# Identity-times-identity matmuls in the waits of the matmul engine, in a two-layer decoder kernel

## The chip, the cores and the metric

The kernel runs on one core of one Trainium2 chip. Its engines are PE (TensorE, matrix products, with its weight loads shown apart as PEld), DVE (VectorE), ACT (ScalarE), POOL (GpSimd) and SP, which issues the DMAs. The metric is device time in microseconds (us), as the median of several runs. One further execution of the program was recorded by the profiler, and all rows below come from it.

## The reference

The input x has 32 sequences of 56 tokens with 256 features, and a context of 32 x 1500 x 64. Two layers follow, each with three sub-blocks, and each sub-block is added to x and layer-normalised:

```
x = _layernorm(x + _L0_attn_ref(x, ...))    # selective scan, 96 channels, 16 states
x = _layernorm(x + _L0_xattn_ref(x, ctx))   # 16 heads against 1500 context keys
x = _layernorm(x + _L0_ffn_ref(x, ...))     # gated feed-forward, 704 wide
x = _layernorm(x + _L1_attn_ref(x, ...))    # causal attention, two query sets
x = _layernorm(x + _L1_xattn_ref(x, ctx))   # causal attention on the context's head
x = _layernorm(x + _L1_ffn_ref(x, ...))     # 32 experts, 8 per token, + a shared one
```

The scan is `x = dA_t * x + dBu_t; y = einsum('bdn,bn->bd', x, C_t)` over time. The last block scores 32 experts for each token (`logits = x @ router_w`), keeps 4 of 8 groups and then 8 experts, and sums their gated outputs with the weights. All of it is in float32.

## The kernel before

Each engine has a program of its own, written by hand, and the engines meet at semaphores: `wait_ge` holds an engine until a count is reached, and `then_inc` raises a count when an instruction is done. There is no scheduler. Work on one engine runs in the order in which it is written. The 1792 tokens are 16 tiles of 112 tokens (two sequences) and four chunks of 448. The partial sums of PE lie in one tensor `ps` of 8 banks.

The stages follow one another, with `norm(k)` between them: DVE computes the layer norm's statistics (lines 520 to 530) and then normalises the 16 tiles one after the other (line 535). For each tile PE makes two transposes with `ident` (line 1395), and for each pair of tiles ACT copies the result to `x_feat` (line 878). Two banks are used in turn, so PE can be a pair ahead of ACT. The next stage's matmuls wait for `x_feat`.

The scan stage (line 593 and 597 on DVE) goes over 16 states. For each state DVE scans 1792 columns into `m_h`, multiplies it by `m_cc`, and raises `m_hc`. PE then adds the state to banks 0 to 3 in `add_state` (line 1426): four matmuls with the identity, 448 columns each. `m_h` has two buffers, so the scan of state n waits for `add_state(n-2)` through `m_ymm`. After the last state ACT copies `m_y` out of the banks tile by tile, PE multiplies each with `m_out` (line 1441), and DVE adds the result to `x_tok` (lines 510 and 513).

The cross-attention stage begins on PE with `key_transposes(0, 0)` (line 1515), which waits for POOL to make the rotated keys (`b_one`, then `b_kvt`). `row_scores` (line 1529) feeds 24 maxima on DVE (line 665).

In the last block PE computes the router's scores (line 1820, 32 matmuls of 32 columns), ACT takes their exponential, and DVE chooses the experts in a long chain of small steps (lines 800 to 839) which ends with `r_sel`. PE transposes the weights (line 1867), ACT copies them to `r_wt` (`r_te`), and SP stores them and loads them back spread over the partitions (`e_tw`). The first two experts' `gate_up` (line 1835) need none of this. The first `down` (line 1846) needs it all. From there the four chunks run over 34 experts each.

Of the kernel before, what the change touches and what calls it, by code (L numbers as in the profile page):

```python
# [80 lines left out]
def build(nc, a, out, stages=6):  # L81
# [3 lines left out]
    def sb(name, shape, dt=F32):  # L85
        size = int(np.prod(shape[1:])) * (2 if dt == BF16 else 4)
        size = (size + 63) // 64 * 64
        h = nc.alloc_sbuf_tensor_at(name, shape, dt, offset=cursor[0])
        cursor[0] += size
        return h  # L90
# [8 lines left out]
    ps = nc.alloc_psum_tensor("ps", [128, 8, 512], F32)  # L99
# [4 lines left out]
    ident = sb("ident", [128, 128])  # L104
# [1272 lines left out]
    def _(pe):  # L1377
        mm = nc.tensor.matmul

        def take_waits():  # L1380


            pe.sem_inc(pe_passed.sem, 1)

        def norm(k):
            if k == stages:
                return
            for t in range(NT):
                pe.wait_ge(xn_rdy.sem, xn_rdy.at(k * NT + t + 1))
                if t >= 4 or k:  # L1390
                    pe.wait_ge(xt_rdy.sem, xt_rdy.at(k * NT + t - t % 2 - 2))
                for q in range(KD):
                    src = xn[:, t % 2, 128 * q:128 * q + 128] if k == 0 else x_tok[:, t, 128 * q:128 * q + 128]
                    at = TILE * (2 * q + t % 2)
                    ins = nc.tensor.transpose(ps[:, XT[t // 2 % 2], at:at + TILE], src, ident[0:TILE, 0:TILE])
                ins.then_inc(xt_mm.sem, 1)

        pe.wait_ge(c_ld.sem, c_ld.at(48))
        norm(0)


        pe.wait_ge(w_ld[0].sem, w_ld[0].at(9 * 16))
        for c in range(NCH):
            pe.wait_ge(xt_rdy.sem, xt_rdy.at(TPC * (c + 1)))
            for k in range(KD):
                ins = mm(ps[0:DI, c, 0:CHUNK], m_in[:, k, :], x_feat[:, k, CHUNK * c:CHUNK * c + CHUNK],
                         start=k == 0, stop=k == KD - 1)
# [3 lines left out]
        for c in range(NCH):  # L1411
            mm(ps[0:DTR + 2 * NS, c, 0:CHUNK], m_xp[:], m_u[:, CHUNK * c:CHUNK * c + CHUNK],
               start=True, stop=True).then_inc(m_mm.sem, 1)
        for c in range(NCH):
            pe.wait_ge(m_dbc_ev.sem, m_dbc_ev.at(c + 1))
            mm(ps[0:DI, 4 + c, 0:CHUNK], m_dt[:], m_dbc[0:DTR, CHUNK * c:CHUNK * c + CHUNK],
               start=True, stop=True).then_inc(m_mm.sem, 1)
        pe.wait_ge(m_silu.sem, m_silu.at(2))
        for c in range(NCH):
            mm(ps[0:DI, c, 0:CHUNK], ident[0:DI, 0:DI], m_ud[:, CHUNK * c:CHUNK * c + CHUNK],  # L1420
               start=True, stop=False, skip_group_check=True)

        def add_state(n, j, last):
            pe.wait_ge(m_hc.sem, m_hc.at(n + 1))
            for c in range(NCH):
                ins = mm(ps[0:DI, c, 0:CHUNK], ident[0:DI, 0:DI], m_h[:, j, CHUNK * c:CHUNK * c + CHUNK],  # L1426
                         start=False, stop=last, skip_group_check=True)
            ins.then_inc(m_ymm.sem, 1)

        with pe.Fori(0, NS // 2 - 1) as i:  # L1430
            for j in range(2):
                add_state(2 * i + j, j, False)
        add_state(NS - 2, 0, False)
        add_state(NS - 1, 1, True)
        pe.wait_ge(m_dl.sem, m_dl.at(2))
        with pe.Fori(0, NT // 2) as i:
            for j in range(2):
                t = 2 * i + j
                pe.wait_ge(m_yev.sem, m_yev.at(t + 1))
                pe.wait_ge(tail_used.sem, tail_used.at(t - 1))  # L1440
                mm(ps[0:TILE, TAIL[j], 0:D], m_y[:, j, :], m_out[:], start=True, stop=True).then_inc(tail_rdy.sem, 1)
        norm(1)
        if stages < 2:
            return
# [61 lines left out]
        def key_transposes(nb, nj):  # L1506
            pe.wait_ge(b_kvt.sem, b_kvt.at(nb + 1))
            if not (isinstance(nb, int) and nb <= 2):
                pe.wait_ge(b_nrm.sem, b_nrm.at(nb - 2))
            if not (isinstance(nb, int) and nb == 0):  # L1510
                pe.wait_ge(b_row.sem, b_row.at(2 * nb))
            take_waits()
            for r in range(3):
                for q in range(4):
                    ins = nc.tensor.transpose(ps[0:DC, r, KP * q:KP * q + KP], b_kv[:, nj, 4 * r + q, :],
                                              ident[0:KP, 0:KP])
                ins.then_inc(b_rmm.sem, 1)
# [60 lines left out]
        def spread(b):  # L1578

            pe.wait_ge(b_rcp.sem, b_rcp.at(b + 1))  # L1580
            for e in range(2):
                ins = mm(ps[:, 0, QUART * e:QUART * e + QUART], b_sel[:, e, :], b_rec[:], start=True, stop=True)
            ins.then_inc(b_spr.sem, 1)

        def sequence(b, j, nb, first=False):


            for u in range(STEPS):
# [14 lines left out]
                if u == 5 and not first:  # L1603
                    spread(b - 1)

        pe.wait_ge(b_one.sem, b_one.at(2))
        key_transposes(0, 0)
        row_scores(0, 0, range(24))
# [18 lines left out]
        for t in range(NT):  # L1627
            if t == NT - 1:
                pe.wait_ge(b_nrm.sem, b_nrm.at(NSEQ))
            project(t)  # L1630
        norm(2)
        if stages < 3:
            return
# [4 lines left out]
        with pe.Fori(0, NCH) as c:  # L1638
# [12 lines left out]
            for s in range(TPC):  # L1651
                pe.wait_ge(tail_used.sem, tail_used.at(2 * NT + TPC * c + s - 1))
                for b in range(FB):
                    m = 128 if b < 5 else 64
                    ins = mm(ps[0:TILE, TAIL[s % 2], 0:D], f_h[0:m, b, TILE * s:TILE * s + TILE], f_d[0:m, b, :],
                             start=b == 0, stop=b == FB - 1)
# [161 lines left out]
        for t in range(NT):  # L1818
            for k in range(KD):
                ins = mm(ps[0:TILE, 4, NE * t:NE * t + NE], x_feat[:, k, TILE * t:TILE * t + TILE], r_w[:, k, :],  # L1820
                         start=k == 0, stop=k == KD - 1)
        ins.then_inc(r_mm.sem, 1)

        def gate_up(c, e, j):

            u = NEX * c + e
            pe.wait_ge(e_gul.sem, e_gul.at(u + 1))
            pe.wait_ge(e_sl.sem, e_sl.at(u - 1))
            pe.wait_ge(e_upr.sem, e_upr.at(u - 1))
            for w in range(2):  # L1830
                cols = [slice(D * w + 128 * k, D * w + 128 * k + 128) for k in range(KD)]
                parts = [(m[:, j, cols[k]], x[:, k, bass.ds(CHUNK * c, CHUNK)]) for k in range(KD)
                         for m, x in ((e_guhi, e_xhi), (e_guhi, e_xlo), (e_gulo, e_xhi))]
                for n, (m, x) in enumerate(parts):
                    ins = mm(ps[:, 2 * w + j, 0:CHUNK], m, x, start=n == 0, stop=n == len(parts) - 1)  # L1835
            ins.then_inc(e_gu.sem, 1)
# [21 lines left out]
                    ins.then_inc(tail_rdy.sem, 2)  # L1858


        pe.wait_ge(e_xl.sem, e_xl.at(1))
        gate_up(0, 0, 0)
        gate_up(0, 1, 1)
        pe.wait_ge(r_sel.sem, r_sel.at(1))
        for c in range(NCH):
            for s in range(TPC):
# [5 lines left out]
        def chunk(c, last):  # L1872

            down(c, 0, 0, first=True)
            gate_up(c, 2, 0)
            with pe.Fori(0, NEX // 4 - 1) as i:
                for e in range(1, 5):
                    down(c, 4 * i + e, e % 2)
                    gate_up(c, 4 * i + e + 2, e % 2)
            for e in range(NEX - 5, NEX - 1):  # L1880
                down(c, e, e % 2)
                if e + 2 < NEX:
                    gate_up(c, e + 2, e % 2)
            if not last:
                gate_up(c + 1, 0, 0)
            down(c, NEX - 1, 1, last=True)
            if not last:
                gate_up(c + 1, 1, 1)
            turn_outputs(c)

        pe.wait_ge(r_te.sem, r_te.at(NCH))
        pe.wait_ge(e_xl.sem, e_xl.at(NCH))
        with pe.Fori(0, NCH - 1) as c:
            chunk(c, False)
        chunk(NCH - 1, True)
# [72 lines left out]
```

## Time and profile before

| what | value |
|---|---|
| median of 3 runs | 2939.71 us (2936.46 to 2942.05) |
| the profiled execution's own time | 2928.26 us |
| its span in the trace | 2926.4 us |
| mean granted clock of PE, as a share of the full one | 0.938 |
| PE busy | 2624.7 us, 90% of the span |
| DVE / POOL / ACT busy | 1688.8 / 1434.0 / 1238.2 us |

The profiled execution is 1.86 us longer than its span, which is what lies around it. A row of the trace gives the start, the time from the first record's start to the last one's end, the engine and line, the output and the inputs, shapes, the number of records, and in brackets how long the engine had stood idle before and what ended that. A float32 matmul makes two records: four matmuls of line 1426 are `x8`. A granted clock of 1.00 is 2.4 GHz and 0.50 is 1.2 GHz, and a value between the two is a stretch with both.

### The profile page before, as it was taken

What the parts mean: (1) busy time and instruction counts of PE and PEld (TensorE: products, weight loads), DVE (VectorE), ACT (ScalarE), POOL (GpSimd) and SP (SyncE); (2) the same over time, 40 slices, a digit from 0 to 9 for tenths busy, and PEclk for the clock granted to TensorE, in tenths of its full rate; (3) what the DMA queues carried; (4) which work ended last, traced back from release to release, by engine and by line L of the source; (5) the groups of instructions that cost most, each with busy time, mean ns of one, the idle gap of its engine ahead of it and who ended that gap; (6) DMA issues with size and microseconds to landing.
All of it is one profiled execution on the core that took longest, in us unless ns stands there. A gap on an engine that the chain in (4) does not pass through costs nothing. (4 is left out here: it accounts for less than half of the span.)

```text
span 2926.4 us, 54489 instructions
## 1 busy us (share of the span) xinstructions
PE 2624.7 (90%) x17640; PEld 1761.8 (60%) x17640; DVE 1688.8 (58%) x2614; ACT 1238.2 (42%) x2354; POOL 1434.0 (49%) x1203
## 2 busy tenths in 40 slices
PE   4257999899999999999999999899988859999997
PEld 1013666555555555555555564577756648888887
DVE  3997666555555555555555322366645466666665
ACT  3112111245555555555555411244334436666654
POOL 0452555545666665666665400144435346665664
PEclk8567999889999999999999999999979879999998
DMA  2352000000000000000000010000000026555554
GB/s 70 85 151 55 26 25 25 24 9 11 10 12 14 10 10 10 10 12 14 10 10 11 15 51 0 2 1 0 0 2 0 9 77 168 153 169 150 166 161 134
DMA packets 88650, 137.19 MB, mean 47 GB/s; under 512 B 14789, under 2 KB 63285, under 8 KB 88598
## 3 DMA queue, kind: packets, MB, share of 16 engines
q1 hardware_dynamic: 88598, 136.49, 16.6%
q8 instruction: 33, 0.54, 0.1%
q14 instruction: 19, 0.16, 0.0%
HBM read 134.14 MB, written 2.31 MB: 47 GB/s over the span
## 5 line engine op out<-in xcount | busy, mean ns | idle before, releaser
L990 ACT ACTIVATE b_pt<-ps 125x448 f32<-125x448 f32 x768 | 399.9, 545 | 515.3 <-PE ps L1549 493.0
L1253 POOL TENSOR_TENSOR b_sum<-b_pt 125x448 f32<-125x448 f32 x384 | 431.2, 1143 | 266.6 <-PE ps L1574 245.5
L665 DVE TENSOR_REDUCE b_mx<-ps 112x1 f32<-112x500 f32 x768 | 460.7, 668 | 147.0 <-PE ps L1529 147.0
L1565 PE MATMUL ps<-b_pt,b_kvr 125*64 125x448 f32 x1536 | 331.0, 552 | 0.4 <-ACT q_ctx L878 0.4
L1547 PE MATMUL ps<-q_all,b_khi 128*125 (+1 forms) x768 | 300.2, 391 | 0.6 <-ACT b_q L980 0.6
L1529 PE MATMUL ps<-b_khi,b_q 96*112 96x500 f32 x768 | 291.9, 424 | 2.8 <-DVE b_klo L659 2.8
L1549 PE MATMUL ps<-b_q,b_klo 128*125 128x448 f32 x768 | 281.4, 366 | 0.0
L1359 POOL TENSOR_TENSOR e_gulo<-e_wgu,e_guhi 128x512 fp32r<-128x512 f32 x136 | 191.9, 1412 | 171.5 <-ACT e_guhi L878 169.9
L1835 PE MATMUL ps<-e_xhi,e_guhi 128*128 (+1 forms) x544 | 201.3, 370 | 10.4 <-issue 10.4
L1835 PE MATMUL ps<-e_xhi,e_gulo 128*128 (+1 forms) x544 | 201.0, 369 | 0.0
L1835 PE MATMUL ps<-e_xlo,e_guhi 128*128 (+1 forms) x544 | 200.4, 368 | 0.0
L1317 POOL TENSOR_TENSOR n_km<-n_kf,n_hm 128x448 f32<-128x448 f32 x128 | 115.7, 934 | 162.3 <-ACT n_kf L878 162.3
L1565 PEld LDWEIGHTS ps<-b_pt,b_kvr 125*64 125x64 f32 x1536 | 93.2, 136 | 152.0 <-issue 117.3
L1529 PEld LDWEIGHTS ps<-b_khi,b_q 96*112 96x112 f32 x768 | 128.3, 177 | 88.8 <-issue 34.1
L854 DVE TENSOR_TENSOR e_hlo<-e_h,e_hhi 128x448 fp32r<-128x448 f32 x136 | 128.0, 941 | 87.8 <-ACT e_hhi L878 87.8
L637 DVE TENSOR_TENSOR a_prod<-ps,a_rope 96x448 f32<-96x448 f32 x256 | 141.7, 613 | 62.3 <-PE ps L1474 62.3
L1426 PE MATMUL ps<-m_h,ident 96*96 96x448 f32 x128 | 80.8, 798 | 104.6 <-DVE m_h L597 104.6
L1364 POOL TENSOR_TENSOR e_dlo<-e_wd,e_dhi 128x256 fp32r<-128x256 f32 x136 | 145.0, 1067 | 51.9 <-ACT e_dhi L878 51.9
L1547 PEld LDWEIGHTS ps<-q_all,b_khi 128*125 128x125 f32 x768 | 143.9, 187 | 40.6 <-issue 19.0
L1211 POOL TENSOR_TENSOR a_rot<-a_prod 96x448 f32<-96x448 f32 x64 | 73.3, 1146 | 183.1 <-DVE a_prod L637 183.1
L1549 PEld LDWEIGHTS ps<-b_q,b_klo 128*125 128x125 f32 x768 | 144.5, 188 | 21.9
L1200 POOL TENSOR_TENSOR m_dbu<-m_du,m_bb 96x1792 f32<-96x1792 f32 x16 | 83.0, 5193 | 150.3 <-DVE m_du L586 90.2
(243 smaller groups left out, 5177.4 us busy)
## 6 DMA issues: line engine op xcount, KB each, us to landing
e_wgu<-in_W_exp SPq DMA_DIRECT2D x136, 256.0 KB, 2.7
e_tw<-route_rows SPq DMA_DIRECT2D x136, 224.0 KB, 3.4
e_wd<-in_W_exp SPq DMA_DIRECT2D x136, 128.0 KB, 2.5
b_kv<-in_ctx SPq DMA_DIRECT2D x32, 375.0 KB
m_bb<-bc_rows SPq DMA_DIRECT2D x16, 672.0 KB, 6.6
m_cc<-bc_rows SPq DMA_DIRECT2D x16, 672.0 KB, 4.6
a_wq<-in_Wq SPq DMA_DIRECT2D x16, 128.0 KB, 2.1
a_wo<-in_Wo_T SPq DMA_DIRECT2D x16, 128.0 KB, 2.1
```

The costliest lines, as they stand in the source:

```text
L637: ins = v.tensor_tensor(a_prod[:, q, k, :].rearrange("p (b s) -> p b s", s=S), ps[0:HALFQ, 2 * q + half, 0:CHUNK].rearrange("p (b s) -> p ...
L665: v.tensor_reduce(b_mx3[:, j, k // 3, k % 3:k % 3 + 1], ps[0:TILE, k % 3, 0:4 * KP], AX.X, ALU.max).then_inc(b_mxd.sem, 1)
L854: v.tensor_tensor(e_hlo[:, j, :], e_h[:, j, :], e_hhi[:, j, :].bitcast(F32), ALU.subtract).then_inc(e_hl.sem, 1)
L990: nc.scalar.activation(b_pt[:, c % 4, CHUNK * g:CHUNK * g + CHUNK], ps[0:KP, 3 + (2 * c + g) % 3, 0:CHUNK], ACT.Exp).then_inc(b_exp.sem, 1)
L1253: ins = p.tensor_tensor(b_sum[:, half], b_pt[:, 2 * u % 4, half], b_pt[:, 2 * u % 4 + 1, half], ALU.add)
L1359: p.tensor_tensor(e_gulo[:, j, :], e_wgu[:, j, :], e_guhi[:, j, :].bitcast(F32), ALU.subtract).then_inc(e_gul.sem, 1)
L1364: p.tensor_tensor(e_dlo[:, j, :], e_wd[:, j, :], e_dhi[:, j, :].bitcast(F32), ALU.subtract).then_inc(e_dl.sem, 1)
L1529: mm(ps[0:TILE, r, 0:4 * KP], b_q[0:MROW, nj, TILE * i:TILE * i + TILE], b_khi[0:MROW, nj, 4 * KP * r:4 * KP * r + 4 * KP], start=True, st ...
L1547: mm(bank, b_khi[:, j, KP * c:KP * c + KP], q_all[:, :, bass.ds(S * b, S)].rearrange("p (i g) s -> p g i s", g=2)[:, g, :, :], start=True, ...
L1549: mm(bank, b_klo[:, j, KP * c:KP * c + KP], b_q[:, j, CHUNK * g:CHUNK * g + CHUNK], start=False, stop=True).then_inc(b_st.sem, 1)
L1565: ins = mm(ps[64 * g:64 * g + 64, 6, 0:CHUNK], b_kvr[:, c, :], b_pt[:, c % 4, CHUNK * g:CHUNK * g + CHUNK], start=c == 0, stop=c == KC - 1 ...
L1835: ins = mm(ps[:, 2 * w + j, 0:CHUNK], m, x, start=n == 0, stop=n == len(parts) - 1)
```

## The change

A function `keep_clock(n, bank)` issues n matmuls of the 128 x 128 identity with itself into a bank whose contents nobody reads at that time. It waits for nothing and signals nothing. It is called in six kinds of places on PE, and no other engine's program changes:

```
+        def keep_clock(n, bank):
+            for _ in range(n):
+                mm(ps[:, bank, 0:128], ident[:], ident[:], start=True, stop=True)
...
         def norm(k):
             if k == stages:
                 return
+            if k:
+                keep_clock(14, 0 if k < 4 else 3)
             for t in range(NT):
                 pe.wait_ge(xn_rdy.sem, xn_rdy.at(k * NT + t + 1))
...
             ins.then_inc(m_ymm.sem, 1)
+            keep_clock(20, 7)
...
+        keep_clock(40, 0)
         pe.wait_ge(b_one.sem, b_one.at(2))
         key_transposes(0, 0)
...
+        keep_clock(40, 7)
         pe.wait_ge(e_xl.sem, e_xl.at(1))
         gate_up(0, 0, 0)
         gate_up(0, 1, 1)
+        keep_clock(50, 7)
         pe.wait_ge(r_sel.sem, r_sel.at(1))
...
         pe.wait_ge(r_te.sem, r_te.at(NCH))
         pe.wait_ge(e_xl.sem, e_xl.at(NCH))
+        keep_clock(45, 7)
         with pe.Fori(0, NCH - 1) as c:
             chunk(c, False)
```

In the scan, PE's rows before were these: a loop over the states but the last two, the last two, and the loop of the products with `m_out`.

```order
L1426 MATMUL ps<-m_h,ident 96x448 x4
L1424 REGISTER_ALU
L1426 MATMUL ps<-m_h,ident 96x448 x4
L1430 REGISTER_ALU
L1430 COMPARE_AND_BRANCH
L1426 MATMUL ps<-m_h,ident 96x448 x8
L1436 UNCONDITIONAL_BRANCH
L1436 ISA
L1441 MATMUL ps<-m_out,m_y 112x256
```

After the change the same place of PE's program reads as follows (line 1388 is `keep_clock`, 1433 is `add_state`, 1449 the product with `m_out`).

```order
L1388 MATMUL ps<-ident 128x128 x20
L1438 REGISTER_ALU
L1438 COMPARE_AND_BRANCH
L1433 MATMUL ps<-m_h,ident 96x448 x4
L1388 MATMUL ps<-ident 128x128 x20
L1433 MATMUL ps<-m_h,ident 96x448 x4
L1388 MATMUL ps<-ident 128x128 x20
L1444 UNCONDITIONAL_BRANCH
L1444 ISA
L1449 MATMUL ps<-m_out,m_y 112x256
```

Twenty extra matmuls stand behind every state, the last one too, where the next row is the first product with `m_out`. In front of each later `norm` there are 14 (here the one that follows the scan's products).

```order
L1449 MATMUL ps<-m_out,m_y 112x256
L1444 REGISTER_ALU
L1444 COMPARE_AND_BRANCH
L1388 MATMUL ps<-ident 128x128 x14
L1402 MATMUL ps<-ident,x_tok 128x112 x32
```

The 14 stand ahead of the first wait for a normalised tile, where before the transposes came straight after the loop.

## Rows read from the trace of the kernel before

**Rows 1.** Page, 40 slices of the span: PE's busy tenths and granted clock.

```profile
PE   4257999899999999999999999899988859999997
PEclk8567999889999999999999999999979879999998
```

**Rows 2.** Timeline, end of the scan: start, length, engine, line, operands, count, idle before.

```profile
172.89 6.29 PE L1426 MATMUL ps<-m_h,ident 96*96 96x448 f32 x8 [3.34 <-DVE m_h L597]
...
240.42 5.35 PE L1426 MATMUL ps<-m_h,ident 96*96 96x448 f32 x8 [4.63 <-DVE m_h L597]
...
246.28 3.25 PE L1426 MATMUL ps<-m_h,ident 96*96 96x448 f32 x8 [0.50 <-DVE m_h L597]
...
250.13 1.12 PE L1441 MATMUL ps<-m_out,m_y 96*112 96x256 f32 x4 [0.60 <-ACT m_y L878]
```

**Rows 3.** Timeline, DVE: the second scan of the 16 and the last.

```profile
108.76 3.88 DVE L593 TENSOR_TENSOR_SCAN m_h<-m_da,m_dbu 96x1792 f32<-96x1792 f32 x1
...
240.29 3.88 DVE L593 TENSOR_TENSOR_SCAN m_h<-m_da,m_dbu 96x1792 f32<-96x1792 f32 x1
```

**Rows 4.** Timeline, PE: products with 128 weight columns, back to back.

```profile
1882.07 2.01 PE L1669 MATMUL ps<-x_feat,n_w 128*128 128x112 f32 x16 [0.89 <-ACT x_feat L878]
1883.92 1.06 PE L1681 MATMUL ps<-x_feat,n_w 128*128 128x112 f32 x8
```

**Rows 5.** Windows: length, busy us (records) of PE, PEld, DVE, ACT, POOL; clock; DMA.

```profile
172.00:180.00 8.00, 6.29 (x8) 2.09 (x8) 8.00 (x2) 0.66 (x1) 4.66 (x1) 0.50 0.67 172
```

**Rows 6.** Timeline, three of five layer norms: first transposes, one DVE row, last copies.

```profile
268.59 4.14 PE L1395 MATMUL ps<-ident,x_tok 112*128 112x112 f32 x20 [3.24 <-DVE x_tok L535]
...
274.92 0.54 ACT L878 ACTIVATE x_feat<-ps 128x448 f32<-128x448 f32 x1 [0.20 <-PE ps L1395]
...
1735.91 5.26 DVE L535 TENSOR_SCALAR x_tok<-x_tok,ln_mean,ln_rstd 112x256 f32<-112x256 f32 x16
1736.38 4.14 PE L1395 MATMUL ps<-ident,x_tok 112*128 112x112 f32 x20 [3.78 <-DVE x_tok L535]
...
1742.70 0.54 ACT L878 ACTIVATE x_feat<-ps 128x448 f32<-128x448 f32 x1 [0.18 <-PE ps L1395]
...
2321.42 7.05 PE L1395 MATMUL ps<-ident,x_tok 112*128 112x112 f32 x32 [2.96 <-DVE x_tok L535]
...
2328.57 0.54 ACT L878 ACTIVATE x_feat<-ps 128x448 f32<-128x448 f32 x1 [0.20 <-PE ps L1395]
```

**Rows 7.** Windows at the norms' starts and within the first (columns as in 5).

```profile
264.00:266.00 2.00, 1.35 (x4) 0.45 (x2) 1.63 (x5) 1.08 (x1) 0.00 (x0) 0.50 0.00 0
...
272.00:274.00 2.00, 1.75 (x13) 1.18 (x12) 1.38 (x5) 1.52 (x3) 0.00 (x0) 1.00 0.00 0
...
2142.00:2144.00 2.00, 1.04 (x3) 0.29 (x1) 0.86 (x3) 0.23 (x1) 0.00 (x0) 0.50 0.00 0
...
2318.00:2320.00 2.00, 0.47 (x3) 0.05 (x1) 1.39 (x7) 0.59 (x1) 0.00 (x0) 1.00 0.00 0
```

**Rows 8.** Timeline, start of the cross-attention: first transposes, the 24 maxima on DVE.

```profile
573.78 2.68 PE L1515 MATMUL ps<-ident,b_kv 125*64 125x125 f32 x12 [9.71 <-POOL b_kv L1230]
...
579.01 14.12 DVE L665 TENSOR_REDUCE b_mx<-ps 112x1 f32<-112x500 f32 x24
```

**Rows 9.** Timeline, the choice of experts and the first expert's second half.

```profile
2329.26 12.13 PE L1820 MATMUL ps<-r_w,x_feat 128*112 128x32 f32 x64 [0.79 <-ACT x_feat L878]
...
2351.82 0.71 PE L1835 MATMUL ps<-e_xhi,e_guhi 128*128 128x448 f32 x1 [10.43 <-issue]
...
2371.60 3.16 PE L1867 MATMUL ps<-ident,r_m 112*32 112x112 f32 x16 [12.06 <-DVE r_m L839]
...
2387.94 1.11 PE L1846 MATMUL ps<-e_hhi,e_dhi 128*128 128x448 f32 x2 [13.18 <-ACT e_hhi L878]
...
2391.24 0.58 ACT L878 ACTIVATE e_hhi<-e_h 128x448 fp32r<-128x448 f32 x1 [1.87 <-DVE e_h L852]
...
2393.39 0.57 PE L1846 MATMUL ps<-e_hhi,e_dhi 128*128 128x448 f32 x2
```

More of the change, by code:

```diff
@@ L1383, in take_waits, with keep_clock @@
             pe.sem_inc(pe_passed.sem, 1)
+        def keep_clock(n, bank):
+            for _ in range(n):
+                mm(ps[:, bank, 0:128], ident[:], ident[:], start=True, stop=True)
         def norm(k):
@@ L1387, in norm @@
                 return
+            if k:
+                keep_clock(14, 0 if k < 4 else 3)
             for t in range(NT):
@@ L1428, in add_state @@
             ins.then_inc(m_ymm.sem, 1)
+            keep_clock(20, 7)
         with pe.Fori(0, NS // 2 - 1) as i:
@@ L1604, in sequence @@
                     spread(b - 1)
+        keep_clock(40, 0)
         pe.wait_ge(b_one.sem, b_one.at(2))
@@ L1858, in turn_outputs @@
                     ins.then_inc(tail_rdy.sem, 2)
+        keep_clock(40, 7)
         pe.wait_ge(e_xl.sem, e_xl.at(1))
@@ L1863, in _ @@
         gate_up(0, 1, 1)
+        keep_clock(50, 7)
         pe.wait_ge(r_sel.sem, r_sel.at(1))
@@ L1892, in _ @@
         pe.wait_ge(e_xl.sem, e_xl.at(NCH))
+        keep_clock(45, 7)
         with pe.Fori(0, NCH - 1) as c:
```

## The prediction

> **What bounds the kernel now.** I read the slices of the page first, then the timeline of PE around each place at which the change puts matmuls, and the granted clock in windows there. The slices [rows 1] show PE full in most of the span, with holes in three kinds of places: the first ten per cent (the scan stage), the slices with a layer norm, and the slices around the choice of experts. The clock is low in the same slices. In the long middle part PE is full at the full clock and the change adds nothing there. So the sum is made place by place, and in each the question is which engine PE waits for, and whether PE is late when it is released.
>
> In the scan DVE sets the pace. Its scans start 131.5 us apart from the second to the sixteenth [rows 3], 14 periods of 9.4 us. PE's four matmuls for a state take 6.3 us at the low clock and 3.25 us at the high one [rows 2, 5], so PE has some 3 to 6 us to spare in each period. In a norm PE waits for the first tile that DVE normalises, 2.96 to 3.78 us [rows 6]. Ahead of the cross-attention it waits 9.7 us for POOL [rows 8], and in the choice of experts for DVE and then for loads, 10.4, 12.1 and 13.2 us [rows 9].
>
> **What one extra matmul costs.** The trace has no 128 x 128 float32 product with itself. The nearest rows have 128 weight columns and 112 moving ones: 16 records start 1.85 us ahead of the next line's, 0.116 us each [rows 4], so two records are 0.23 us at the high clock. Scaling the 448-column records (3.25 us for 8 [rows 2]) to 128 columns also gives 0.23. At the low clock the router's records take 12.13/64 = 0.19 us with 112 weight columns [rows 9], 0.217 with 128, so 0.43 us. The same scaling of 6.29 us gives 0.45. I take 0.23 and 0.43. In sets: 14 are 3.2 us or 6.0, 20 are 4.6 or 8.6, 40 are 9.2 or 17.2, 45 are 10.4, 50 are 11.5. Where a set begins at the low clock I let the clock rise after 3.4 us: in the first norm the transposes began at 268.6 at the low clock and ran at 1.00 from 272 on [rows 6, 7]. Then 14 take 4.8 us and 40 take 10.8.
>
> **The scan.** At the high clock a state and its 20 matmuls take 3.0 + 4.6 = 7.6 us, under the 9.4 us of DVE. A late `add_state` only hurts when the scan two states on finds its buffer taken, and in the trace each `add_state` has a whole further period for that. So the 15 inner sets hide behind DVE, and speeding `add_state` up gains nothing either. If that cover were gone, each 0.1 us over 9.4 would cost 1.6 us over 16 states. The end is another matter. The last two states are ready at 240.42 and 246.28, and the first product with `m_out` started at 250.13 [rows 2]. Now PE has 3.0 + 4.6 + 3.0 + 4.6 = 15.2 us to do from 240.42, so that product starts at 255.6 instead. What is queued behind the last 20 matmuls is this product, and ACT, DVE and the whole next norm wait for it; the sixteen products after it go on at DVE's pace as before. **Cost 5.5 us**, from 4.8 (0.21 us a matmul) to 9.4 (the first of the two at the low clock, and dearer matmuls).
>
> **The five norms.** Where PE comes in at the high clock, 14 matmuls (3.2 us) fit in the wait: 3.78 us after the cross-attention, 2.96 us after the last attention (0.2 us late). Then the transposes start at the high clock and DVE's 5.26 us for 16 tiles set the pace, with some 1.2 us behind it for the last transposes and the copy. After the cross-attention the last copy ends at 1742.3 and not at 1743.24, a gain of 0.9; in the last norm at 2327.5 and not 2329.11, a gain of 1.6, as there all 32 transposes ran at the low clock [rows 6]. The norm after the feed-forward lies between the two (I take 1.3). Together **3.8 us gained**.
>
> Two norms begin at the low clock: after the scan, and after the causal attention (0.50 in both [rows 7]; the second repeats the first's pattern, with a wait of 2.96 us). There 14 matmuls take 4.8 us (6.0 if the clock does not rise) against a wait of 3.24, so the first transpose is 1.6 to 2.8 us late. From first transpose to last copy the trace has 6.87 us [rows 6]; at the high clock I estimate 6.1, eight pairs at 0.68 and the two ends. So the loss is 0.8 to 2.0, I take 1.2, and 1.4 for the second. **Cost 2.6 us.** A cover of 3.24 us is thus too short here for what is put under it.
>
> The row at 272 to 274 us is told once more here, since a rule speaks against these gains: the clock is 1.00 while PE does nothing but transposes [rows 7]. The Trainium skill, "TensorE: Matmul & The Clock Gate", section "Part 4: PE-mode transpose", says that the full clock does not engage for transposes. By that rule the 3.8 us would be lost; by the row they stand, and I go by the row.
>
> **Start of the cross-attention.** PE comes in at the low clock; 40 matmuls take 10.8 us (12.4 if the clock rises twice as late) against 9.7 of waiting [rows 8]. So the transposes are 1.1 to 2.7 us late, and their first four give back 0.4 at the high clock. DVE's maxima behind them run at 0.59 us each, 14.12 us in all, whatever PE does. **Cost 1.2 us** (0.7 to 2.3).
>
> **The choice of experts.** The router's 32 products run at 0.19 us a record and stand on the path: the exponential and DVE's chain wait for the last. At 0.116 they would end 4.7 us earlier. But their 32 columns leave PE thinly used, and in the trace such a stretch ended at the low clock (the scan's products with `m_out`, high at first, 0.50 at the end [rows 7]). I take **2.5 gained**, from 0 to 4.7. The set of 40 behind them fits (9.2 to 10.8 against 10.43), and `gate_up` and 50 more follow: 10.8 + 4.8 + 11.5 = 27.1 us, where DVE's result comes 30.2 us after the router (2329.26 + 12.13 to 2371.60). If a matmul cost 0.27 this cover would be gone. The transposes of the weights go from 3.16 to 1.9 us, of which ACT's copies let 0.7 through: **0.7 gained**. The 45 matmuls behind the copies are done at about 2385.8, and the first `down` comes at 2387.94; from there to the second `down` the trace has 5.45 us, of which the high clock could save 1.5, no more, as the second's `e_hhi` landed at 2391.82 [rows 9]. The clock may fall in the 2 us between. **1.0 gained** (0 to 1.5).
>
> **The sum.** Costs 5.5 + 2.6 + 1.2 = 9.3; gains 3.8 + 2.5 + 0.7 + 1.0 = 8.0. Net +1.3 us on the profiled execution's 2928.26 us, 2929.6. The median of the runs lies 11.45 us above that execution, so I move the median: 2939.71 + 1.3 = **2941 us**. With every term at its kind end it is -4.6 us (costs 7.4, gains 12.0), with every term at its bad end +13 us (costs 16, gains 3). A measurement of this kernel tells changes over about 0.2% (5.9 us) from none.
>
> **Rivals.** *The scan becomes PE's.* If the clock stays low there, a state takes 6.0 + 8.6 = 14.6 us and DVE waits: 5.2 us x 15 = +78 us, 3018 us. The point from which it decides is 0.32 us a matmul with `add_state` at the high clock. For it: the whole window at 172 us stayed at 0.50 [rows 5]. Against it: PE idled 3.3 us and more ahead of each state there, and now would idle some 1.8.
>
> *The scan's tail weighs more.* The long periods of DVE let the clock fall, one of the last two states is done at the low clock, the first product with `m_out` comes 9 us late, and the router gains nothing: +9 us or so, 2949. The trace speaks for it with 5.35 us for the state at 240.42; against it, that PE will not have been idle for 4.6 us.
>
> *The routing keeps the high clock throughout.* Then the router gives 4.7, the experts' start 1.5 and the norms 4.4; with the kind costs the time comes to -5 us, and -6 or more if the clock also helps the short products of the second layer, some of which ran at the low clock: 2934. Against it stands the thin use of PE in the router.
>
> *The clock changes nothing.* If the gaps left over are enough for it to fall each time, all gains go and the delays stay: +9.3 us, 2949. The 30 us chain of DVE in the choice of experts is untouched in any case.
>
> **How the numbers follow.** Forecast 0.66; the scan PE-bound 0.06; a heavier tail or no effect on the clock 0.20; routing at the high clock 0.08. The forecast's own range is 2935 to 2947. To leave out no more than 2 in 10 I take 2932 to 2951, which reaches over the heavy tail and the kind end, with the spread of the runs shown (some 3 us to each side), and leaves out the PE-bound scan. Slower by over 0.2%: 0.25, the two bad cases and a little less than none of the forecast; same 0.66; faster 0.09.
>
> **What would show it.** In the profile after: 20 extra matmuls in 4.3 to 5 us in the scan and scans still 9.4 us apart; the first product with `m_out` 5 to 6 us after the last state's end, where before it came at once; the first norm and the one after the causal attention with their first transposes later than DVE's first tile; the other three with transposes at the high clock; the router's records at 0.116 us for part of the stretch. Wrong would be: scans further apart than 9.4 us (DVE waiting for PE), the high clock lost inside the sets, or a router that runs as before.

## The result, and the profile after

| | before | after |
|---|---|---|
| median | 2937.61 us (9 runs, 2932.88 to 2945.17) | 2927.74 us (9 runs, 2917.30 to 2931.89) |
| ratio, with its 95% interval | | 0.9957 [0.9942, 0.9972] |
| the profiled execution's own time | 2928.26 us | 2929.72 us |
| mean granted clock in it | 0.938 | 0.962 |

The change makes the kernel faster, by 9.9 us going by the medians and 12.6 by the middle of the ratio, where 2941 us (2932 to 2951) was forecast. (Below, a gain in us beside a ratio is the ratio's distance from 1 times 2937 us.) The two profiled executions say the opposite: the one after is 1.46 us *longer*. Both are true, and the gap between them is what this study is about.

The page after, to be read against [rows 1] (PE's busy tenths, then its granted clock in tenths, 40 slices):

```profile
PE   4489999999999999999999999999988899999997
PEclk8798999989999999999999999999969999999999
```

The first slices now have 4, 8 and 9 where 2, 5 and 7 stood, the slice with the choice of experts has 9 for 5, and the clock is higher at both places. In the middle little has changed. PE busier is not PE nearer its end: the added matmuls are in these tenths.

The end of the scan on PE, which answers to [rows 2] (start, length, engine, line, operands, records, idle time before it and what ended that):

```profile
240.97 4.94 PE L1433 MATMUL ps<-m_h,ident 96*96 96x448 f32 x8 [2.02 <-DVE m_h L597]
245.75 4.63 PE L1388 MATMUL ps<-ident 128*128 128x128 f32 x40
250.21 3.17 PE L1433 MATMUL ps<-m_h,ident 96*96 96x448 f32 x8
253.22 4.63 PE L1388 MATMUL ps<-ident 128*128 128x128 f32 x40
257.69 1.03 PE L1449 MATMUL ps<-m_out,m_y 96*112 96x256 f32 x4
```

Twenty matmuls take 4.63 us. The first product with `m_out` stands behind the last set and starts at 257.69, where it was 250.13 [rows 2]. On DVE the scans go on as they did [rows 3], 9.45 us apart:

```profile
108.50 3.88 DVE L593 TENSOR_TENSOR_SCAN m_h<-m_da,m_dbu 96x1792 f32<-96x1792 f32 x1
...
240.83 3.88 DVE L593 TENSOR_TENSOR_SCAN m_h<-m_da,m_dbu 96x1792 f32<-96x1792 f32 x1
```

Norms, the start of the cross-attention, and the choice of experts after, on PE, against [rows 6, 8, 9]:

```profile
272.60 4.86 PE L1388 MATMUL ps<-ident 128*128 128x128 f32 x28
277.30 0.93 PE L1402 MATMUL ps<-ident,x_tok 112*128 112x112 f32 x8
...
572.02 9.10 PE L1388 MATMUL ps<-ident 128*128 128x128 f32 x80
583.10 2.68 PE L1523 MATMUL ps<-ident,b_kv 125*64 125x125 f32 x12 [1.98 <-issue]
...
1742.33 3.29 PE L1388 MATMUL ps<-ident 128*128 128x128 f32 x28
1746.27 5.47 PE L1402 MATMUL ps<-ident,x_tok 112*128 112x112 f32 x32 [0.66 <-DVE x_tok L535]
...
2335.06 9.90 PE L1829 MATMUL ps<-r_w,x_feat 128*112 128x32 f32 x64 [0.79 <-ACT x_feat L878]
...
2375.26 3.17 PE L1878 MATMUL ps<-ident,r_m 112*32 112x112 f32 x16 [3.52 <-DVE r_m L839]
2379.05 10.31 PE L1388 MATMUL ps<-ident 128*128 128x128 f32 x90 [0.62 <-ACT r_wt L878]
2391.69 0.72 PE L1855 MATMUL ps<-e_hhi,e_dhi 128*128 128x448 f32 x2 [2.32 <-ACT e_hhi L878]
```

A set that begins at the high clock (3.29 us for 14) leaves 0.66 us of its wait over; one that begins at the low clock (4.86) makes the first transpose late. The router takes 9.90 us instead of 12.13. Windows of the same kernel (length, then busy us and records of PE, PEld, DVE, ACT and POOL, then PE's clock, the DMA's share and GB/s) show where the clock held:

```profile
1746.00:1752.00 6.00, 4.83 (x32) 3.16 (x32) 5.05 (x16) 3.98 (x8) 0.00 (x0) 1.00 0.00 0
...
2335.20:2344.80 9.60, 9.60 (x65) 9.60 (x65) 0.00 (x0) 5.85 (x8) 0.00 (x0) 0.62 0.22 68
2375.30:2378.50 3.20, 3.12 (x16) 2.18 (x16) 0.00 (x0) 1.64 (x4) 0.00 (x0) 0.50 0.00 0
2379.20:2389.00 9.80, 9.80 (x89) 9.80 (x90) 0.00 (x0) 1.64 (x2) 0.00 (x0) 1.00 0.22 64
2391.70:2396.90 5.20, 5.20 (x18) 4.62 (x19) 3.08 (x4) 2.18 (x5) 4.28 (x4) 0.67 0.69 205
```

It held through the transposes of a norm, and was lost inside the router, in the 3.52 us ahead of the weights' transposes, and in the 2.32 us ahead of the first `down`.

### The profile page after: what moved, and what is told of

Read it like the earlier page. It is cut to its first block and busy times, and to the rows that moved or that the text cites. A ratio compares the mean times of both kernels' runs of the same rounds, so it can differ in the third digit from the quotient of the medians.

```text
span 2927.9 us, 56749 instructions
## 1 busy us (share of the span) xinstructions
PE 2725.1 (93%) x18770; PEld 1881.2 (64%) x18770; DVE 1687.5 (58%) x2614; ACT 1237.3 (42%) x2354; POOL 1435.5 (49%) x1203
## 3 DMA queue, kind: packets, MB, share of 16 engines
q1 hardware_dynamic: 88598, 136.49, 16.5%
## 5 line engine op out<-in xcount | busy, mean ns | idle before, releaser
L659 DVE TENSOR_TENSOR b_klo<-ps,b_khi 64x500 fp32r<-64x500 f32 x96 | 64.4, 671 | 148.1 <-ACT b_khi L878 148.1
```

## The experiments

In its total the profiled execution after agrees with the prediction's sum (+1.46 us, forecast +1.3); its single terms do not all, as told further down. So the first theory, A, was that the profiled execution of before is a quick one that does not stand for the median. The rivals were that some part gains more than its stage shows: the scan's sets, the norms' sets, or the routing's. First came the kernel before as it is, and each part alone.

**The kernel before, unchanged.** No edit.

> The kernel before once more, unchanged. Theory A (the profiled execution of before, 2928.3 us, was some 9 us quicker than this kernel mostly is, and what the change gains lies in stages that looked clean in that one trace): span near 2936 us, and against the trace of before the extra 8 to 10 us stand in stages in which PE is the bound (the loop of the cross-attention, the projection behind it, the loop over the experts) as stretches at the low clock. Theory B (the stage lengths of the trace of before are typical, and the runs are longer around or between the stages for another reason): the stages agree with the trace of before within 1 us each and the span is 2926 to 2928 us. Ratio 1.000 by both, within 0.15%.

Median 2937.09 us (12 runs, 2931.69 to 2948.29), ratio 1.0007 [0.9996, 1.0018]. This trace is of an execution of 2948.29 us, 20 us longer than the first trace of the same program. Of 94 other timed executions of this program in the study only one was quicker than the 2928.26 us of the first trace, and none was slower than these 2948.29; their median is 2937.2. So the two traces show the two ends of this program, and neither shows a usual execution. In the second trace all five norms look like the last one of [rows 6]. The one after the cross-attention, and what follows it:

```profile
1741.48 6.90 PE L1395 MATMUL ps<-ident,x_tok 112*128 112x112 f32 x32 [3.77 <-DVE x_tok L535]
1749.47 3.31 PE L1647 MATMUL ps<-x_feat,f_g 128*128 x4 [1.09 <-ACT x_feat L878]
```

Its windows over the transposes of the five norms (the clock is the third figure from the end):

```profile
269.50:276.50 7.00, 6.58 (x32) 5.02 (x30) 4.42 (x14) 4.02 (x8) 0.00 (x0) 0.50 0.00 0
1742.00:1749.00 7.00, 6.38 (x30) 4.47 (x28) 4.27 (x14) 4.33 (x8) 0.00 (x0) 0.53 0.00 0
1882.00:1889.00 7.00, 6.80 (x32) 4.86 (x31) 5.07 (x17) 3.90 (x8) 0.00 (x0) 0.52 0.00 1
2156.00:2163.00 7.00, 6.87 (x32) 5.29 (x32) 4.71 (x15) 3.81 (x7) 0.00 (x0) 0.50 0.01 2
2339.00:2346.00 7.00, 6.86 (x32) 5.27 (x32) 4.71 (x15) 3.81 (x7) 0.00 (x0) 0.50 0.01 2
```

The first trace of the same program had its clock back within the norm after the cross-attention, by its windows:

```profile
1737.00:1740.00 3.00, 2.91 (x16) 2.20 (x15) 3.00 (x10) 1.65 (x4) 0.00 (x0) 0.54 0.00 0
1740.00:1743.00 3.00, 2.24 (x16) 1.48 (x16) 1.18 (x4) 2.45 (x5) 0.00 (x0) 1.00 0.00 0
```

and its feed-forward begins, in the timeline, with

```profile
1743.70 1.77 PE L1647 MATMUL ps<-x_feat,f_g 128*128 x4 [1.09 <-ACT x_feat L878]
```

So in one execution the clock rises inside the transposes and the next stage starts at 2.4 GHz (1.77 us for the first four records of the feed-forward), in another it stays at 1.2 GHz and the next stage starts there too (3.31 us). The same stages in the two traces of before, and after; the lengths are differences of the starts and ends of rows:

| stage, us | before | before, second trace | after |
|---|---|---|---|
| first norm: first transpose to last copy | 6.88 | 7.70 | 5.70 |
| last copy to the first product with `a_whi` | 3.79 | 5.33 | 3.79 |
| feed-forward | 128.84 | 130.38 | 128.84 |
| second layer's causal attention on x | 262.17 | 264.49 | 261.20 |
| second layer's attention on the context | 166.55 | 173.30 | 166.55 |
| span | 2926.4 | 2946.4 | 2927.9 |

Which of these rows hang on the clock in the norms is told from all traces together, at the end of this section.

**The scan's sets alone**, all other `keep_clock` calls taken out of the changed kernel.

```diff
-            if k:
-                keep_clock(14, 0 if k < 4 else 3)
...
-        keep_clock(40, 0)
...
-        keep_clock(40, 7)
...
-        keep_clock(50, 7)
...
-        keep_clock(45, 7)
```

> Only the 20 matmuls behind each state, none of the others. By the trace after, the first product with the output weights comes 7 to 8 us later (8.7 against 5.4 us from the last scan's end to the last state's end, then 4.3 against 0.6 us). Theory A with the gain in the later stages: slower than before by 6 to 8 us (ratio 1.002 to 1.003). Rival (the scan itself or what follows it is where the gain is): faster than before, 0.997 or less, in spite of the later product.

Ratio 1.0025 [1.0014, 1.0037], 2945.22 us: the sets in the scan cost 7.4 us. The end of its scan:

```profile
245.04 4.63 PE L1388 MATMUL ps<-ident 128*128 128x128 f32 x40
249.50 3.17 PE L1431 MATMUL ps<-m_h,ident 96*96 96x448 f32 x8
252.51 4.63 PE L1388 MATMUL ps<-ident 128*128 128x128 f32 x40
256.98 1.03 PE L1447 MATMUL ps<-m_out,m_y 96*112 96x256 f32 x4
```

The first product with `m_out` is 6.3 to 6.9 us later than in the two traces of before (250.13 and 250.69). The tail explains nearly all of the cost.

**The sets in the norms and ahead of the cross-attention alone.**

```diff
-            keep_clock(20, 7)
...
-        keep_clock(40, 7)
...
-        keep_clock(50, 7)
...
-        keep_clock(45, 7)
```

> Only the 14 matmuls ahead of the five norms and the 40 ahead of the cross-attention. By the sum of the stages of the trace after: +1.2 at the cross-attention's start, +0.1 and +0.4 at the norms that begin at the low clock, -0.8, -1.2 and -1.6 at the others: -2 us. Theory A in its form that dips of the clock in the long loops depend on when a loop starts: anything from -12 to +3 us, with the stages of the long loops shorter or longer, and the norms as above. Rival (the gain is in the norms by themselves): -10 us or more with the long loops unchanged.

Ratio 0.9962 [0.9944, 0.9980], 2926.72 us: -11 us, where the sum of stages had said -2. This part alone gains as much as the whole change does. Its own trace is of an execution at its median. Against the mean of the two traces of before it is 11.5 us shorter: transposes to last copy in the five norms -7.6, late first transposes +3.6, the router -2.5 (its records start at the high clock, 9.60 us), the second layer's attention on the context -2.4, the first product with `a_whi` -0.8, and -1.8 in all the rest, of both signs. Not all of this is shown to come from the sets. The rows that the sets touch directly (the five norms from DVE's first step to the last copy, the start of the projection, the router) are together 5.2 us shorter than in the first trace of before and 9.4 us shorter than in the second. The 2.4 us of the attention on the context lie inside what that stage varies by (end of this section).

**The sets of the routing alone** (the other three calls taken out).

> Only the sets of 40, 50 and 45 in the choice of experts. By the trace after, nothing between the router and the first expert moved by more than 0.2 us, but for the router itself, which depends on the norm ahead: 0 us within 1.5, ratio 1.000. Rival (these sets keep the clock up in the expert loop that follows): the expert loop, 520.4 us from the first product to the last in the trace of before, is shorter by 3 us or more and the ratio is 0.998 or less.

Ratio 0.9990 [0.9977, 1.0002], 2933.45 us. This does not tell a gain of 3 us from none. (The three parts together make -6.7 us.) Here nothing stands ahead of the last norm, and its trace has the router at the low clock as before:

```profile
2333.63 12.13 PE L1825 MATMUL ps<-r_w,x_feat 128*112 128x32 f32 x64 [0.79 <-ACT x_feat L878]
```

The router's gain is thus bought in the norm ahead of it.

The next runs cut the change further, against 2936.62 us for before.

**The change without the scan's sets.**

```diff
-            keep_clock(20, 7)
```

> The change without the 20 matmuls behind each state. Theory A (the gain is in the norms and the stages that start behind them, the scan's sets only cost): the cost of scan_only, 7 us, is saved on top of the change: ratio 0.9945 to 0.993 against before, 2917 to 2922 us. Rival (the parts only help together, the high clock being carried from the scan on): no better than the change, 0.9957 or more.

Ratio 0.9958 [0.9943, 0.9973], 2925.89 us (6 runs): no better than the change's first measurement, and less than I expected. By the expectation's own words this is, barely, the rival's case. But the norms' sets gained as much with nothing in the scan (0.9962), so the parts do not need each other. Why less than 7 us was saved is not settled. The trace is of the slowest execution and has the second layer's attention on the context at 170.88 us, where the change's had 166.55; this stage varies from trace to trace.

**The change without the sets behind the last two states.**

```diff
-            keep_clock(20, 7)
+            if not isinstance(n, int) or n < NS - 2:
+                keep_clock(20, 7)
```

> The change without the sets behind the last two of the 16 states; those behind the first 14 stay. If the scan's cost is the delay of the first product with the output weights alone: that product comes within 1 us of the last state's end, 7 us earlier than in the trace after, and the ratio is 0.9935 to 0.9945, as for the kernel without any set in the scan. If the inner sets cost too (PE late inside the scan): half of that or less is saved, 0.995 or more.

Ratio 0.9952 [0.9937, 0.9966], 2922.42 us (5 runs). The first product with `m_out` follows the last state as in [rows 2]:

```profile
244.87 3.25 PE L1433 MATMUL ps<-m_h,ident 96*96 96x448 f32 x8 [0.91 <-DVE m_h L597]
248.72 1.12 PE L1450 MATMUL ps<-m_out,m_y 96*112 96x256 f32 x4 [0.60 <-ACT m_y L878]
```

It starts 9.0 us earlier than after the change and 1.4 us earlier than before, so the inner sets do not make PE late. The ratio itself lies where the expectation put inner sets that cost (0.995 or more), but its interval covers both cases.

**Only the norms that PE enters at the high clock, and only those that it enters at the low one.** All other sets are out; in the norm `if k:` becomes

```diff
+            if k in (2, 3, 5):
```

> Only the 14 matmuls ahead of the norms behind the cross-attention, the feed-forward and the last attention, where PE comes in at the high clock. Theory A: per norm the transposes save 1.5 us against the trace of the control (7.5 to 7.7 us there), the feed-forward behind the first of them saves 1.5 to 2.6 us (130.4 and 131.5 us in traces without the set, 128.84 with it), the router 2.3: together -7 to -9 us, ratio 0.997. Rival (the gain of norm_only is in the two norms that begin at the low clock): ratio 0.9985 or more.

Ratio 0.9980 [0.9967, 0.9992], 2929.34 us: -5.9 us. In its trace PE came into the last norm at the low clock after all: the set took 5.13 us there, and the first transpose came 3.81 us behind DVE's first step, not 2.0. And the other two:

```diff
+            if k in (1, 4):
```

> Only the 14 matmuls ahead of the other two norms, behind the scan and behind the causal attention. Theory A: against the control's trace the transposes start 0.6 to 1.6 us later and save 2.0, the projection's start behind the scan saves 1.5 us (5.33 to 3.79), the second cross-attention some: -2 to -5 us, ratio 0.9985 to 0.9993. Theory of the prediction (these sets are late and cost 2.6 us together): +2 to +3 us, ratio 1.001.

Ratio 0.9994 [0.9979, 1.0009], 2934.79 us. No change is inside the interval; a cost of 2.6 us, as forecast for these two, is at its edge. The two runs together give -7.6 us, and with the 40 matmuls ahead of the cross-attention it was -11; the intervals do not tell these apart, and the 40 were not run alone.

The last runs asked whether it is the clock that gains, and not that PE is merely kept occupied, and whether shorter sets do better.

**Sets of the norms and the cross-attention with 16 moving columns** instead of 128, as many of them.

```diff
-                mm(ps[:, bank, 0:128], ident[:], ident[:], start=True, stop=True)
+                mm(ps[:, bank, 0:16], ident[:], ident[:, 0:16], start=True, stop=True)
```

> The sets ahead of the norms and of the cross-attention (as in norm_only), with 16 moving columns in each matmul in the place of 128. The weights loaded are the same, so PE is occupied for about as long (0.1 us a record, as for the products with 16 columns in the trace of before), but the array does an eighth of the work. Theory A (the gain of norm_only is the granted clock at which the transposes and the next stage start): the clock has fallen by the transposes in most norms, the copies end 6.9 to 7.7 us after the first transposes and not 5.7 to 6.1, the router takes 12.1 us, and the ratio is 0.998 to 1.001. Rival (any occupation of PE ahead of the norms gives the gain): as norm_only, 0.9945 to 0.998.

Ratio 1.0050 [1.0036, 1.0063], 2952.65 us. Rows of its first and last norm, with the router, and the clock in the first norm's set, in its transposes and in the router:

```profile
265.80 5.99 PE L1388 MATMUL ps<-ident 128*128 128x16 f32 x28
271.63 7.03 PE L1402 MATMUL ps<-ident,x_tok 112*128 112x112 f32 x32
...
2347.68 5.84 PE L1388 MATMUL ps<-ident 128*128 128x16 f32 x28
2353.36 7.03 PE L1402 MATMUL ps<-ident,x_tok 112*128 112x112 f32 x32
2361.18 12.13 PE L1828 MATMUL ps<-r_w,x_feat 128*112 128x32 f32 x64 [0.79 <-ACT x_feat L878]
```

```profile
266.00:271.50 5.50, 5.50 (x29) 5.50 (x28) 4.94 (x20) 0.22 (x1) 0.00 (x0) 0.50 0.00 0
272.00:278.50 6.50, 6.38 (x32) 4.99 (x30) 2.03 (x7) 3.75 (x7) 0.00 (x0) 0.50 0.00 0
2362.00:2373.00 11.00, 11.00 (x61) 11.00 (x60) 0.00 (x0) 5.16 (x8) 0.00 (x0) 0.50 0.19 60
```

PE is full and the clock stays at 1.2 GHz. In three of the norms the sets last 5.8 to 6.0 us, so their first transposes, and the key transposes, come late: 13.7 us in all against the second trace of before. Measured were 14.7, more than either theory had, and nothing comes back. In the other two norms the sets are over in time (3.2 and 3.3 us), and from first transpose to last copy it is 7.54 and 7.59 us, as without a set. Occupying PE is not what gains; the clock is.

**Shorter sets, none in the scan.** Nine matmuls in each norm, 30 ahead of the cross-attention, the routing as in the change.

```diff
-                keep_clock(14, 0 if k < 4 else 3)
+                keep_clock(9, 0 if k < 4 else 3)
...
-            keep_clock(20, 7)
...
-        keep_clock(40, 0)
+        keep_clock(30, 0)
```

> The change without the scan's sets, 9 matmuls ahead of each norm in the place of 14, and 30 ahead of the cross-attention in the place of 40; the choice of experts as in the change. If 14 are only late (1.2 to 1.8 us where they begin at the low clock): the first transposes come 2.0 to 2.5 us after the norm's first step in all five norms, the copies still end 5.7 to 6.1 us later, and the ratio is 0.993 to 0.995. If 9 are too few to hold or raise the clock until the transposes: copies 6.9 to 7.7 us, ratio 0.9955 to 0.998.

Ratio 0.9951 [0.9935, 0.9967], 2921.51 us (6 runs, 2916.43 to 2927.45). Its first norm:

```profile
264.50 3.62 PE L1388 MATMUL ps<-ident 128*128 128x128 f32 x18
267.96 5.45 PE L1402 MATMUL ps<-ident,x_tok 112*128 112x112 f32 x32
```

The set is over before the tile comes: from DVE's first step of the norm to the first transpose it is 2.0 us, as before, where the change needs 3.25. The transposes run at the high clock all the same. The router gains less than behind 14: it takes 10.48 us here, and 9.2 to 9.9 there.

**The change once more**, on the same chip.

> The change itself, once more, beside the two others on one chip, to tell whether dropping the scan's sets and shortening the others is a gain over it. Theory A (the scan's sets cost 7 us): 0.9955 to 0.9975 against before, and slower than short_sets by 5 us or more. Rival (the scan's sets cost nothing beside the others, as the equal ratios of the change and of no_scan suggest): within 3 us of short_sets.

Ratio 0.9974 [0.9962, 0.9986], 2932.19 us (12 runs, 2923.99 to 2935.91). The change's two measurements, -12.6 and -7.6 us, agree between 0.9962 and 0.9972; the sum of the parts lies just above that. The short sets' median is 10.7 us under this one, and all twelve of the change's runs here lie above it. The short sets have the lowest median of the study and beat the kernel before clearly. They can't be told apart from the change's first measurement (0.9957), from the change without the scan's sets (0.9958) or without its last two (0.9952). So it is seen in the rows that nine matmuls suffice to have the transposes on time at the high clock; that nine are quicker than fourteen is not shown by the times.

**All traces together.** Six traces have norms with no set in front of them, 25 in all. In 8 of these the clock rose within the transposes, and from first transpose to last copy it was 6.87 to 7.29 us; in 17 it was low for most or all of that time (0.50 to 0.56 on average), and it was 7.54 to 7.70 us. The last norm is among the 17 in each of five traces. In all 35 norms behind 14 or nine matmuls of 128 columns the clock stood at 1.00, and it was 5.70 to 6.18 us. The start of the projection took 3.78 to 3.79 us behind such a set and up to 5.34 without one. The feed-forward is less sure: 128.84 us in four of the seven traces with such a set ahead of the norm before it, 130.53 in the three others. There the clock fell as the feed-forward began (0.55 from 1743.90 to 1746.90 in the trace of the norms' sets alone, after 1.00 in the transposes):

```profile
1743.85 3.03 PE L1655 MATMUL ps<-x_feat,f_g 128*128 x4 [1.09 <-ACT x_feat L878]
```

The second layer's attention on the context took 164.7 to 173.3 us in six traces without such a set ahead of the norm before it, and 166.5 to 170.9 in seven with one. That the sets shorten it, as the table seems to say, is not shown.

## Why the prediction was wrong

**The step that failed** is the last one of the sum: "so I move the median". The prediction took the stage lengths of one execution, added its terms, and moved the median by the same amount. But the norms' term is not a constant. In that execution the clock rose by itself within four of the five norms (6.87 to 7.29 us from first transpose to last copy, 7.69 in the fifth), and a set could only save the part of each norm ahead of the rise; the stages behind started at 2.4 GHz anyway and were counted with nothing. In the second trace of the same program the clock did not rise, and there a set saves the whole of the transposes' slowness (7.54 to 7.70 us down to 5.70 to 6.11) and the slow start of the projection (5.33 to 3.79). Of the 25 norms without a set, 17 are like that. The prediction had 3.8 gained, 2.6 and 1.2 lost for the sets in norms and ahead of the cross-attention, none in all, and 2.5 for the router behind them. That is 2.5 us gained in all. Measured, this part gives -11 us (-16.4 to -5.9). Taken apart, it is the two costs that missed: the sets ahead of the norms entered at the low clock gave -1.8 us (2.6 lost, by the forecast), and the set ahead of the cross-attention delayed its transposes in none of the six traces that have it (1.2 lost, by the forecast); the three other norms with the router gave -5.9, as forecast. In the rows that the sets touch, its trace is 5.2 us shorter than the quick trace of before and 9.4 us shorter than the second: the working was done on an execution that 93 of 94 others do not reach. The 11.45 us between the profiled time and the median was the sign. The spread of the runs ("some 3 us to each side") is more than this effect, though: with a set ahead of every later norm the change's nine runs still spread over 14.6 us.

That the sum met the profiled execution (+1.46 us for +1.3) was luck in part. The terms below come to +3.3 us in that trace, and stages that were counted with nothing gave back 1.8.

Why the clock rises within a norm in one execution and not in another, of one program, stays open.

**The price of a matmul**: right. 40 records in 4.63 us is 0.116 each, as taken, and 14 matmuls from the low clock on took 4.86 us, where 4.8 was taken.

**The inner sets of the scan hide**: right. The scans are 9.45 us apart (9.40 before), and DVE waited for PE 1.2 us in all (0.6 before).

**The scan's tail**: mis-sized. 5.5 us forecast; the first product came 7.56 us later, and the scan's sets alone cost 7.4 us. One of the last two states still ran partly at the low clock (4.94 us, clock 0.62 from 241 to 245.5), as the rival of a heavier tail had it.

**Norms entered at the high clock**: in the profile as forecast (0.8, 1.2 and 1.6 us shorter from first transpose to last copy; 0.9, 1.3 and 1.6 said). By the medians too: -5.9 us for these three alone, with the router behind the last, where 3.8 and 2.5 were said. For the last norm this holds by luck: in five of the six traces with 14 matmuls ahead of it PE came in at the low clock, and the set took 4.4 to 5.2 us.

**Norms entered at the low clock**: 1.2 and 1.4 us lost were forecast. After, the first transposes are 1.25 and 1.6 us late, and the copies 1.2 us quicker than in the quick trace, 2.0 than in the other: +0.1 and +0.4 by the one, -0.7 and -0.4 by the other. The estimate of 6.1 us for the transposes was too long; a late start behind a set has several of DVE's tiles waiting, and 5.7 is what it takes. By the medians the two sets gave -1.8 us (-6.2 to +2.6).

**What the rule on transposes says.** The Trainium skill, "TensorE: Matmul & The Clock Gate", section "Part 4: PE-mode transpose", says that the full clock does not engage for transposes. The second trace of before agrees: 0.50 to 0.53 in its windows over all five norms. The first trace does not, and after a set the clock stays at 1.00 through them. What the rows bear out is weaker: transposes alone did not dependably raise the clock (it rose in 8 of 25 norms), and the clock was not lost within them in the 35 norms behind a set of 128 columns, though in three it fell with the first products behind them. I weighed the rule against one row of one execution and let that row decide.

**Start of the cross-attention**: 1.2 us later, as forecast (key transposes 10.91 us behind the stage before, 9.71 then), but not by the forecast's cause, so by luck. The 40 matmuls ended at 581.12, 1.98 us ahead of the key transposes, and did not outlast the wait. The transposes started 0.1 us behind the end of POOL's keys, as before (573.68, then 573.78):

```profile
581.20 1.80 POOL L1230 TENSOR_TENSOR b_kv<-b_kv,b_tmp 125x768 f32<-125x768 f32 x1
```

POOL's work on this stage itself began 2.2 us behind the projection's last product, and 1.3 us in the first trace of before. In the six traces without this set the stretch took 9.68 to 10.54 us, so its length varies by itself.

**The router**: 2.23 us gained, 2.5 forecast, and it follows from the norm's set.

**The weights' transposes and the first `down`**: 0.7 and 1.0 forecast, 0 and 0.15 measured in this trace. The clock fell in the 3.52 and 2.32 us of idle time behind the sets, which the prediction had named for the second and not for the first. In four of the six traces with these sets the weights' transposes did run at the high clock (1.71 to 1.97 us for 3.16), and the first `down` came 15.1 to 15.3 us behind their start and not 16.3 to 16.5; in two of the six it was 3.9 us from the first `down` to the second, not 5.45. So these gains come in some executions and not in others.

**The rival "the clock changes nothing"** falls with the 16-column sets: that is what it would look like, +14.7 us (it was put at +9.3).

## What to carry to other kernels

Before a term is added to a profiled time, ask how that execution stands to the median; where they differ by more than the terms, take further traces of the same program (two were its two ends here) before believing stage lengths that hang on a clock. Work that fills a wait only to keep a clock must end before what PE waits for comes (nine matmuls in each norm did here, fourteen often did not), and it has no place ahead of work that is on the path, as behind the last two states of the scan. Its gain is mostly in what stands behind the wait.

## What the runs showed of the hardware

The granted clock rises at different points in different executions of one program: the twelve executions of the unchanged kernel spread over 16.6 us, and the mean clock goes with the time, in the change's nine runs too (0.968 at 2917.30 us, 0.960 at 2931.89). A full PE was not enough: in the thin sets (busy 5.50 us of 5.50) and in the router behind them (11.00 of 11.00) the clock stayed at 0.50. What the stage before left counts for the next one: the router took 12.13 us in every trace in which it was entered at the low clock, and 2.2 to 3.0 us less wherever 14 matmuls of 128 columns stood ahead of the norm in front of it (1.65 less behind nine).
